# A selective scan on eight cores: three of four tiles of the output summed by transposing matmuls in PSUM

## The diff under test

Three of the four token tiles now go by ScalarE and TensorE, one by VectorE. The sum bank of such a tile is started with the skip product, in a layout with channels on the partitions; each state's scaled tile is then the stationary operand of four accumulating transposes against the identity, so the sum stands with channels on the partitions. ScalarE copies it to SBUF. These three tiles no longer pass `turn_y`; the gating multiply is split into an instruction for the three tiles and one for the fourth. The banks are given out anew: three to the sums, one to `turn_h`, two to everything else outside the decay.

```diff
-KEPT = (0, 2)
-POOL_BANKS, KEPT_BANKS, DECAY_BANKS, NKEPT = (0, 1, 2, 3), (4, 5), (6, 7), 2
-BANKS_FOR = {'turn_h': (2, 3), 'gate': (0, 1), 'up': (0, 1), 'x_turn': (0, 1, 3), 'h_turn': (0, 1, 3), 'h_turn_rest': (0, 1, 3), 'down': (0, 1, 3), 'turn_in': (3,), 'project_in': (3,), ... the same (3,) for the rest of the mixer}
+KEPT = (0, 1, 2)
+POOL_BANKS, KEPT_BANKS, DECAY_BANKS, NKEPT = (0, 1, 2), (3, 4, 5), (6, 7), 3
+BANKS_FOR = {'turn_h': (2,), 'gate': (0, 1), 'up': (0, 1), 'x_turn': (0, 1), ... (0, 1) for all others}
+KEPT_AT, VECTOR_AT = [slice(*at) for at in ((0, 3), (3, 4))]
 # schedule(): costs and waits of skip, turn_y, keep, keep_out, act_u
-            use("skip", u, d, parts=[(940, [])], readers=[("ACT", 480)])
+            use("skip", u, d, parts=[(235 * len(BY_VECTOR), [])], readers=[("ACT", 160 + 80 * len(BY_VECTOR))])
-                    step("PE", 896, "keep", m, k, ...)
+                    step("PE", 440 + 900 * (n == 0), "keep", m, k, ...)
-            step("DVE", 660, "keep_out", u, k, ...)
+            step("ACT", 570, "keep_out", u, k, ...)
 # SBUF
-        csb = sb("csb", [P, 2, UK, 2 * NS])
+        csb = sb("csb", [P, 2, UK, NS])
-        summed = sb("summed", [P, 2, D])
+        summed = sb("summed", [P, D])
 # ScalarE
                 def skip(u, d):
-                    A.activation(y[:, u % 2, :, d * P:(d + 1) * P], bank_of("skip", u, d)..., ACT.Copy)
+                    A.activation(y[:, u % 2, VECTOR_AT, d * P:(d + 1) * P], bank_of("skip", u, d)...[:, VECTOR_AT, :], ACT.Copy)
+                def keep_out(u, k):
+                    at = KEPT.index(k)
+                    a.wait_ge(S["kept_sum"], len(KEPT) * (NS * (u + 1) - 1) + at + 1)
+                    ...
+                    A.activation(y[:, u % 2, k, :], bank(KEPT_BANKS[at]), ACT.Copy).then_inc(S["kept_out"], 1)
 # TensorE
                 def skip(u, d, _):
-                    for k in range(UK):
+                    for k in BY_VECTOR:
                 def keep(m, k):
-                    T.matmul(bank(KEPT_BANKS[at]), ident[:, :], kept[:, no % NKEPT, :], start=(n == 0), stop=(n == NS - 1))\
-                        .then_inc(S["kept_sum"], 1)
+                    sum_bank, scaled = bank(KEPT_BANKS[at]), kept[:, no % NKEPT, :]
+                    if n == 0:
+                        for d in range(ND):
+                            T.matmul(sum_bank[:, d * P:(d + 1) * P], skip_diag[:, d, :], u_act[:, d, k * P:(k + 1) * P],
+                                     start=(d == 0), stop=False, skip_group_check=True)
+                    for d in range(ND):
+                        last = T.matmul(sum_bank[:, d * P:(d + 1) * P], scaled[:, d * P:(d + 1) * P], ident[:, :],
+                                        start=False, stop=(n == NS - 1), is_transpose=True, skip_group_check=True)
+                    last.then_inc(S["kept_sum"], 1)
                 def turn_y(u, d, _):
-                    for k in range(UK):
+                    for k in BY_VECTOR:
 # VectorE
                 def act_u(u, d):
+                        v.wait_ge(S["kept_sum"], len(KEPT) * (NS * (u - 1) + 1))
-                def keep_out(u, k):
-                    V.tensor_tensor(y[:, u % 2, k, :], y[:, u % 2, k, :], bank(KEPT_BANKS[at]), ALU.add)
                 def turn_y(u, d):
-                    V.tensor_tensor(fused[:, d, :], z_of(u, d), bank_of("turn_y", u, d), ALU.mult).then_inc(S["read_by_DVE"], 1)
+                    if d == 0:
+                        v.wait_ge(S["kept_out"], len(KEPT) * (u + 1))
+                    V.tensor_tensor(tiles(fused[:, d, :])[:, KEPT_AT, :], tiles(z_of(u, d))[:, KEPT_AT, :],
+                                    y[:, u % 2, KEPT_AT, d * P:(d + 1) * P], ALU.mult)
+                    V.tensor_tensor(tiles(fused[:, d, :])[:, VECTOR_AT, :], tiles(z_of(u, d))[:, VECTOR_AT, :],
+                                    tiles(bank_of("turn_y", u, d))[:, VECTOR_AT, :], ALU.mult).then_inc(S["read_by_DVE"], 1)
```

More of the change, by code:

```diff
@@ L36 @@
 RMS_EPS = 2.0 ** -23
-KEPT = (0, 2)
-POOL_BANKS, KEPT_BANKS, DECAY_BANKS, NKEPT = (0, 1, 2, 3), (4, 5), (6, 7), 2
-BANKS_FOR = {'turn_h': (2, 3), 'gate': (0, 1), 'up': (0, 1), 'x_turn': (0, 1, 3), 'h_turn': (0, 1, 3), 'h_turn_rest': (0, 1, 3), 'down': (0, 1, 3), 'turn_in': (3,), 'project_in': (3,), 'project_x': (3,), 'turn_c': (3,), 'project_dt': (3,), 'skip': (3,), 'project_z': (3,), 'turn_y': (3,), 'project_out': (3,)}
+KEPT = (0, 1, 2)
+POOL_BANKS, KEPT_BANKS, DECAY_BANKS, NKEPT = (0, 1, 2), (3, 4, 5), (6, 7), 3
+BANKS_FOR = {'turn_h': (2,), 'gate': (0, 1), 'up': (0, 1), 'x_turn': (0, 1), 'h_turn': (0, 1), 'h_turn_rest': (0, 1), 'down': (0, 1), 'turn_in': (0, 1), 'project_in': (0, 1), 'project_x': (0, 1), 'turn_c': (0, 1), 'project_dt': (0, 1), 'skip': (0, 1), 'project_z': (0, 1), 'turn_y': (0, 1), 'project_out': (0, 1)}
 NDEC, NST, NB = len(DECAY_BANKS), 3, 3
@@ L158, in schedule @@
     LATER = {"ffn_out", "h_turn", "x_turn", "h_step", "x_step", "project_out", "accumulate", "softplus", "keep_resid",
-             "keep_out", "turn_y", "feed", "gate_up", "skip", "delta_u", "h_turn_rest", "down", "scan", "project_x"}
+             "keep_out", "turn_y", "feed", "keep", "gate_up", "skip", "delta_u", "h_turn_rest", "down", "scan", "project_x"}
     for part, ns, lag in ((("gate", 0), 550, 4200), (("gate", 1), 1100, 3600), ((0,), 550, 5500), (("up", 0), 550, 7000),
@@ L302, in mixer_start @@
             step("ACT", 520, "tanh_u", u, d, after=[("DVE", "tap", u, d, TAPS - 1)] + [("DVE", "act_u", u, d - 2)])
-            step("DVE", 600, "act_u", u, d, after=[("ACT", "tanh_u", u, d), product(u - 1), ("ACT", "skip", u - 1, ND - 1)])
+            step("DVE", 600, "act_u", u, d, after=[("ACT", "tanh_u", u, d), product(u - 1), ("ACT", "skip", u - 1, ND - 1)] +
+                     [("PE", "keep", NS * (u - 1), k) for k in KEPT])
         use("project_x", u, parts=[(870, [("DVE", "act_u", u, d)]) for d in range(ND)], readers=[("ACT", 530)],
@@ L346, in gated @@
         def gated(d):
-            use("turn_y", u, d, parts=[(450, [("DVE", "accumulate", NS * (u + 1) - 1, UK - 1), ("DVE", "keep_out", u, KEPT[-1]),
+            use("turn_y", u, d, parts=[(113 * len(BY_VECTOR), [("DVE", "accumulate", NS * (u + 1) - 1, UK - 1), ("ACT", "keep_out", u, KEPT[-1]),
                                               ("POOL", "keep_resid", min(u + 1, NU - 1))])],
-                readers=[("DVE", 600)], all_banks=u + 1 == NU)
+                readers=[("DVE", 730)], all_banks=u + 1 == NU)
         if u + 1 < NU:
@@ L392, in mixer_scan @@
                 if k in KEPT:
-                    step("PE", 896, "keep", m, k, after=[("ACT", "accumulate", m, k)] + [("DVE", "keep_out", u - 1, k)] * (n == 0))
+                    step("PE", 440 + 900 * (n == 0), "keep", m, k, after=[("ACT", "accumulate", m, k)] + [("ACT", "keep_out", u - 1, k)] * (n == 0))
         for k in KEPT:
-            step("DVE", 660, "keep_out", u, k, after=[("PE", "keep", NS * (u + 1) - 1, k)])
+            step("ACT", 570, "keep_out", u, k, after=[("PE", "keep", NS * (u + 1) - 1, k)])
     reader = lambda k: "ACT" if k in KEPT else "DVE"
@@ L412, in schedule @@
             needs[key].append((k, delay))
-    RELEASED = {("DVE", "keep_out", NU - 1, k): (b,) for k, b in zip(KEPT, KEPT_BANKS)}
+    RELEASED = {("ACT", "keep_out", NU - 1, k): (b,) for k, b in zip(KEPT, KEPT_BANKS)}
     RELEASED.update({("DVE", "scan", NS * NU - 1, d): (DECAY_BANKS[(ND * (NS * NU - 1) + d) % NDEC],) for d in range(ND - NDEC, ND)})
@@ L981, in stats @@
                     for n, k in enumerate(tiles, sums_no[which, u, group, part] - len(tiles)):
-                        if n >= 2:
-                            a.wait_ge(S["stat_sums"], n - 1)
+                        if n:
+                            a.wait_ge(S["stat_sums"], n)
                         mean, squares = mv[:, which, u, k, 0:1], mv[:, which, u, k, 1:2]
                         if part == 0:
-                            ins = A.activation(summed[:, n % 2, :], unit(u)[:, k, :], ACT.Copy, scale=-1.0 / D, accum_out=mean)
+                            ins = A.activation(summed[:, :], unit(u)[:, k, :], ACT.Copy, scale=-1.0 / D, accum_out=mean)
                         else:
-                            ins = A.activation(summed[:, n % 2, :], unit(u)[:, k, :], ACT.Square, bias=mean, accum_out=squares)
+                            ins = A.activation(summed[:, :], unit(u)[:, k, :], ACT.Square, bias=mean, accum_out=squares)
                         ins.then_inc(S["stat_sums"], 1)
@@ L1055, in turn_c @@
                         a.wait_ge(S["y_acc"], len(BY_VECTOR) * NS * (u - 1))
-                    A.activation(csb[:, u % 2].rearrange("p t n -> p (t n)"), bank_of("turn_c", u)[:, 0:UK * 2 * NS], ACT.Copy)\
+                    A.activation(csb[:, u % 2], bank_of("turn_c", u)[:, 0:UK * 2 * NS].rearrange("p (t n) -> p t n", n=2 * NS)[:, :, NS:], ACT.Copy)\
                         .then_inc(S["read_by_ACT"], 1)
@@ L1077, in skip @@
```

(29 more changed lines are left out.)

## The computation

```python
x = x + 0.5 * ffn(layernorm(x))          # FP4-rounded inputs and weights, 256 -> 704 -> 256
x = x + mixer(layernorm(x))
x = x + 0.5 * ffn(layernorm(x))

def mixer(x):                             # 512 inner channels, 16 states
    xn = x * rsqrt(mean(x * x) + eps) * norm_w
    x_ssm, x_gate = split(xn @ w_in)
    u = silu(causal_conv(x_ssm, 4 taps))
    dt, B, C = split(u @ w_x)
    delta = softplus(dt @ w_dt + 2 * b_dt)
    h[t] = exp(delta[t] * A) * h[t-1] + delta[t] * u[t] * B[t]     # for each channel and state
    y[t] = sum over the 16 states of h[t] * C[t]  +  u[t] * D       # D: the skip term
    return (y * silu(x_gate)) @ w_out + x
```

## The kernel as it stood

| what | value |
|---|---|
| time, median of 2 runs | 875.53 us (851.43 and 899.63) |
| profiled execution, own time | 839.58 us |
| its span on the slowest core | 837.8 us (8 cores: 832.0 to 837.8) |
| granted TensorE clock, 8 cores | 0.965 to 0.979 |
| TensorE matmul busy | 710.3 us, 85% |
| TensorE weight load busy | 437.1 us, 52% |
| VectorE busy | 759.9 us, 91% |
| ScalarE busy | 531.7 us, 63% |
| GpSimd busy | 482.0 us, 58% |
| VectorE scans that began between 300 and 700 us | 171, four for each state |

### Its profile

How to read it: one execution, slowest core, us unless ns; L and a number is a source line. 1 busy time by engine, 2 the same in 40 slices (tenths; PEclk the granted TensorE clock), 3 DMA queues, 4 the chain that set the end, 5 groups by cost and what they waited for, 6 DMA issues and landing times. The chain is left out here.

```text
span 837.8 us, 10219 instructions; the slowest of 8 cores (832.0 to 837.8 us)
## 1 busy us (share of the span) xinstructions
PE 710.3 (85%) x3028; PEld 437.1 (52%) x3028; DVE 759.9 (91%) x1119; ACT 531.7 (63%) x1082; POOL 482.0 (58%) x357
## 2 busy tenths in 40 slices
PE   0589999888789888887898988996798787999997
PEld 0356646444453654455555555562464453667665
DVE  6899898999999779999997699999889999998983
ACT  2845677987745846668868369865964666563441
POOL 1735514987841389878411987574589778521311
PEclk9999999999998999999999999998899999999999
DMA  8200010121101001110001010120001111000000
GB/s 238 50 1 1 1 38 3 51 47 32 35 1 40 1 13 40 50 43 20 1 2 39 5 46 32 34 62 15 13 26 45 38 44 46 0 14 1 13 20 26
DMA packets 20391, 25.68 MB, mean 31 GB/s; under 512 B 5536, under 2 KB 11552, under 8 KB 20336
## 3 DMA queue, kind: packets, MB, share of 16 engines
q1 hardware_dynamic: 20336, 25.02, 10.4%
HBM read 22.79 MB, written 2.23 MB: 30 GB/s over the span
## 5 line engine op out<-in xcount | busy, mean ns | idle before, releaser
L894 POOL TENSOR_TENSOR state<-du,b_sb 128x1024 f32<-128x1024 f32 x128 | 302.6, 2386 | 72.3 <-PE ps L1263 69.2
L1484 DVE TENSOR_TENSOR_SCAN state<-ps,state 128x512 f32<-128x512 f32 x256 | 300.6, 1208 | 4.6 <-ACT ps L1090 4.0
L1090 ACT ACTIVATE ps<-delta,a_neg 128x511 f32<-128x511 f32 x256 | 175.0, 688 | 73.9 <-DVE state L1484 72.1
L1263 PE MATMUL ps<-ident,state 128*128 128x128 f32 x1024 | 159.7, 286 | 58.1 <-ACT kept L1113 29.6
L1263 PEld LDWEIGHTS ps<-ident,state 128*128 128x128 f32 x1024 | 118.9, 144 | 152.0 <-ACT kept L1113 59.2
L1326 PE MATMUL ps<-wgu,xqT 128*128 128x352 f32 x512 | 176.8, 481 | 8.5 <-DVE hm L1570 3.6
L1274 PE MATMUL ps<-kept,ident 128*128 128x512 f32 x256 | 137.2, 621 | 0.4 <-ACT kept L1113 0.3
L1326 PEld LDWEIGHTS ps<-wgu,xqT 128*128 128x128 f32 x512 | 94.3, 196 | 71.6 <-issue 31.9
L927 POOL TENSOR_TENSOR hq<-hq,h_scale 128x704 f32<-128x704 f32 x32 | 47.4, 1480 | 119.7 <-DVE hq L647 119.7
L1113 ACT ACTIVATE kept<-ps,csb 128x512 f32<-128x512 f32 x128 | 87.0, 680 | 32.7 <-PE ps L1263 32.1
L1352 PE MATMUL ps<-wd,hqT 128*128 128x256 f32 (+1 forms) x384 | 98.9, 395 | 3.7 <-ACT hqT L1167 3.6
(11 more groups left out here) (149 smaller groups left out, 1009.9 us busy)
## 6 DMA issues: line engine op xcount, KB each, us to landing
b_sb<-b_rows SPq DMA_DIRECT2D x64, 256.0 KB, 3.2
tokens<-in_L_attn_x SPq DMA_DIRECT2D x4, 512.0 KB, 10.1
out<-tokens SPq DMA_DIRECT2D x16, 128.0 KB, 1.7
win<-in_L_attn_w_in SPq DMA_DIRECT2D x1, 1024.0 KB, 10.8
y<-in_L_ffn_w_down SPq DMA_DIRECT2D x1, 704.0 KB, 8.3
delta<-in_L_ffn_w_gate SPq DMA_DIRECT2D x1, 512.0 KB, 5.8
du<-in_L_ffn_w_up SPq DMA_DIRECT2D x1, 512.0 KB, 9.5
wout<-in_L_attn_w_out SPq DMA_DIRECT2D x1, 512.0 KB, 10.0
```

What stands on the lines that cost most here:

```text
L894: ins = G.tensor_tensor(state[:, m % NST, of, :], du[:, u % 2, of, :], b_sb[:, m % NB, :].unsqueeze(1).to_broadcast([P, ND // 2, UT]), ALU ...
L1090: A.activation(decay[:, c % NDEC, 1:], delta[:, u % 2, d, 1:], ACT.Exp, scale=a_neg[:, d, n:n + 1])\
L1263: last = T.transpose(bank_of("turn_h", m, k)[:, d * P:(d + 1) * P], state[:, m % NST, d, k * P:(k + 1) * P], ident[:, :])
L1484: V.tensor_tensor_scan(state[:, m % NST, d, :], decay[:, c % NDEC, :], state[:, m % NST, d, :], 0.0, ALU.mult, ALU.add).then_inc(S["scan_d ...
```

## A guess before measuring

VectorE was taken to set the pace, TensorE close behind. Of VectorE's 50 us less, half was counted, TensorE and the single bank taking up the rest: 839.6 - 24 is about 816 us, range 796 to 846 us.

## Timing with the edit

Run time went up by 0.93%.

The changed kernel took 853.1 us (median of 44 runs) against 851.3 us (42 runs) for the kernel before. In many executions of either kernel some cores, mostly in pairs, have a lower granted clock for a while and take 10 us or more longer; the ratios leave the longest of these executions out, and spans are also given over the cores without such a stretch, called clean cores here. The ratio is 1.0093, 95% interval 1.0066 to 1.012: slower by 0.9%. The clean cores took 842.8 us (median) against 836.3 to 837.1 us for those of the kernel before in four sets of runs, 0.7 to 0.8% more. Forecast were 816 us and a gain. The profiled execution took 848.99 us, its slowest core 847.2 us; the granted clock of TensorE, mean of the eight cores, is 0.946 where it was 0.974.

The account below looks back on a forecast made before the run.

Parts of the forecast that it names:

- sets the pace: Between about 80 and 760 us: VectorE paces, busy 97% and 94% of two stretches, TensorE close behind at 82% and 93%.
- VectorE loses about 50 of its 760 us: VectorE: 64 multiply-adds into y (47 us) and 8 additions of PSUM sums (6 us) fall away, less the gating multiply's split.
- The gating term: VectorE's gating multiply becomes two instructions, some 16 times 0.15 us more by estimate.
- Half of VectorE's gain reaches the end: Whole kernel: of VectorE's 50 us half counts, since TensorE with 685 us and the single bank take up the rest.
- About 25 of 710 us less on TensorE: TensorE: 192 sums of 0.62 us take 120 us for 137, and 48 transposes of y fall away, 7 us.
- doesn't take over: ScalarE: added copies, less a narrower skip copy, raise it from 532 to 580 us, 69% of the span.
- The single bank "fits": Transposed state, one PSUM bank for two: about 7 us by estimate, within the 9.3 us a state has.
- its rival: Transposed state's banks: 75 us of waits double over 700 us, half unfilled; about 870 us; chance 0.12 for any slower result.
- the scans' buffers come free later: Scans behind the transposed state's single bank: their buffers are released later; no size given.

## Review

### Why the prediction was wrong

The forecast was 816 us and a gain, from VectorE as the engine that sets the pace, less 50 us of work; the kernel became 0.9% slower. The prices of single operations were right but for one, the gating multiply. What failed is the step from work removed to time removed, on both engines, and the single bank, which had no term of its own in the sum. Spans below are medians over the cores whose granted clock had no long lowered stretch: 836.3 to 837.1 us for the kernel before, 842.8 us for the changed one.

- **"VectorE loses about 50 of its 760 us": its busy time fell by 7.6 us.** 46.5 us of multiply-adds and 5.4 us of additions went as forecast, but 11.1 us came back in the gating multiply, 17.3 us in three FP4 steps on x, 6.2 us in the first decay, and smaller sums elsewhere. The gating term was estimated at 2.4 us: counted was the cost of splitting, not that its second operand moved from PSUM to SBUF. With SBUF it took 792 to 2593 ns where a GpSimd instruction was running when it started (7 of 12), 532 to 560 ns where none was; the half that still reads PSUM took 273 to 281 ns in either case. The costliest of the FP4 steps started beside GpSimd 10 times of 32 (1425 ns on average, 411 ns otherwise), in the kernel before 3 times.
- **"Half of VectorE's gain reaches the end": 5 us of 38 did where VectorE really had less to do.** With the changed kernel's instructions, the banks of before (which leaves tiles 1 and 2 to one sum bank, so their sums are wrong) and the gating multiply named in the ordering function as a port user, VectorE was busy 721.7 us instead of 759.9 us. The span was 831.4 us instead of 836.3 us, 0.6% less, and VectorE's idle time grew from 77.9 to 117.5 us. 97% busy in a stretch was read as "sets the pace", but ScalarE, TensorE and VectorE hand each state around, and each waits for the others.
- **"About 25 of 710 us less on TensorE": 18.5 us less, and 28 us more of idle time (127.5 to 155.4 us).** Its mean granted clock fell from 0.974 to 0.946; the time at the lower of its two levels (1.2 GHz) went from between 37 and 59 us a core to between 88 and 105 us, and the prediction had no term for it. The 18.5 us already hold what this cost. One run has this part alone: with nothing changed but identity sums into transposes, order and banks held, the sums took 52 us less. Read on the four cores without a long lowered stretch, some 19 us of it came back as matmuls at the lower level, some 27 us as idle time, most of it before the state's transposes, and the span fell by 4.4 us (836.6 to 832.2 us; the ratio of that run is 1.001, 0.9934 to 1.0085). The Trainium skill, page "TensorE: Matmul & The Clock Gate", section "What's actually happening", says that the gate follows how busy TensorE has been. These cores agree: TensorE was busy 81 to 82% of the span at a granted clock of 0.947 to 0.959, in the kernel before 85% at 0.965 to 0.979.
- **ScalarE "doesn't take over": right.** 572 us, forecast 580.
- **The single bank "fits": it cost 10 to 16 us in each of three pairs of kernels, more than the rest of the change gained.** Taking the bank from the kernel before lengthened the span from 837.1 to 852.8 us. Giving it back to the changed kernel shortened it from 842.8 to 828.0 us, and with the gating multiply named as a port user from 841.5 to 831.4 us. The forecast counted TensorE's waits for this bank, and its rival had them double; they didn't grow (75 us became 67 us from 300 to 700 us). GpSimd's wait for the transposes did, from 69 to 128 us over the span: the prediction says that "the scans' buffers come free later", but gave this no term of its own, only a share in the half of VectorE's gain that it left out. The size isn't settled, since each of these kernels has an order of its own. Two orders of the same instructions differed by 0.2% and 0.4%, less than the 1.2 to 1.9% of the bank. Against it stand two runs: with the changed order held, a second bank for the state made the kernel 3.7% slower, and with two banks for the state but only two for all else it was 3.7% slower than the kernel before.

The main cause, as far as the runs carry it: the work saved came back as longer instructions and as waiting, and the bank given away cost more than what was left. With the banks of before (and tiles 1 and 2 in one sum bank), the same instructions made the kernel 1.1% faster (828.0 us for 837.1 us, of the 24 us forecast only 9); with one bank for the state it was 0.7% slower (842.8 us). VectorE's busy time shows 44 of its 52 us refilled, 35 of them by the gating multiply, three steps on x and the first decay, which take longer when they start beside GpSimd's work. TensorE's saving went into the lower clock and into waits for the other engines. What stays open is how much of the bank's 10 to 16 us is the order that comes with it, and why transposing sums for two tiles alone, with all banks and an order of their own, took 856.5 us where with the order of before held they took 832.2 us. A gating multiply that reads PSUM in the changed order wasn't tried on the chip.

### What to carry to other kernels

Work taken off an engine that is 90% busy is not time taken off: look first at what the rest of its instructions will now meet (a shared port, a lower clock, the next hand-over), and note where a moved operand will be read from. A buffer that "fits" by its mean rate can still cost, so price the wait of every engine behind it. In a kernel whose order is computed, every edit brings a new order as well; compare more than one order on each side, or hold the order, before a difference of 1 to 3% is given to the edit. And compare two changed kernels directly, on cores with a like history of the clock, and not through two ratios to a third. An order planned for one set of waits can run slower with weaker ones: it took 876.3 us for 842.8 us here.

### What the runs showed of the hardware

A VectorE multiply of 64 elements per partition took 4.54 us because a GpSimd multiply of 2,048 elements had started 0.25 us before it; the same VectorE took 0.27 to 0.28 us for 128 elements with one operand in PSUM, whether a GpSimd instruction was running or not. Float32 transposes that accumulate in PSUM (16 states, on top of a matmul) cost what plain ones cost, 283 ns and 290 ns mean. A float32 transpose took 282 ns at the upper level of TensorE's clock and 425 ns at the lower. And replacing 256 wide float32 matmuls by 512 narrow transposes, with the same order around them, took the mean granted clock from 0.965 to 0.979 down to 0.947 to 0.959 on the cores that had no long stretch at 0.81.
